# Pacing of the gathers in a four-layer graph network: a wait for the gather two in front in place of a group 9 to 16 back

### Which function is being tuned?

```python
def gat_layer(x, src, dst, W, a_s, a_d, b, heads, outc):   # twice, edges plus self loops
    h = (x @ W).reshape(N, heads, outc)
    e = leaky_relu((h * a_s).sum(-1)[src] + (h * a_d).sum(-1)[dst], 0.2)
    p = exp(e - segment_max(e, dst)[dst])
    alpha = p / (segment_sum(p, dst)[dst] + 1e-16)
    return segment_sum(h[src] * alpha[:, :, None], dst).reshape(N, heads * outc) + b
def rgcn_layer(x, src, dst, edge_type, W, root, bias):      # twice
    out = x @ root + bias
    for r in range(8):
        mask = (edge_type == r)
        s = segment_sum(x[src] * mask[:, None], dst)
        out = out + (s / clip(segment_sum(mask, dst), 1.0)[:, None]) @ W[r]
    return out
x = x + gat(relu(layernorm(x)), ...)
x = x + rgcn(relu(layernorm(x)), ...)
h = relu(layernorm(x))                                      # the edge-wise mix
f = 0.1 + h * (1 - h / 5) * (h - 1)
x = x + f + segment_sum(w[:, None] * h[src] * h[dst] / (5 + 0.9 * h[src] + 0.1 * h[dst]), src)
h = relu(layernorm(x))                                      # the last layer, 90 relations
msg = einsum('ei,eio->eo', h[src], W_rel[rel_type]) * score(h[src], edge_attr, h[dst])
x = x + segment_sum(msg, dst)
```

### Which lines change?

Two helpers are new. Gathers increment two semaphores in turn, and ahead of gather s GpSimd waits until gather s - 2 has landed. Consumers wait for the count of gathers up to the end of their group on both semaphores. This is done in seven runs of gathers: in front of the sort, two parts in the first attention layer (96 and 296), the second attention layer, both relational layers and the last layer. The gathers of the mix and the scatters stay as they were. The diff, cut to the helpers and one stage (the others are changed alike):

```diff
+def two_back(engine, landing, s):
+
+    if s >= 2:
+        hold(engine, landing[s % 2], 16 * (s // 2))
+
+
+def landed(engine, landing, n):
+
+    engine.wait_ge(landing[0], 16 * ((n + 1) // 2))
+    if n > 1:
+        engine.wait_ge(landing[1], 16 * (n // 2))
...
-            gat_in = [sem(f"gat_in{n}") for n in range(T // BATCH)]
+            gat_in = [sem("gat_in0"), sem("gat_in1")]
...
                 def _(pool):
                     for s in range(T):
                         if s % QN == 0 and s >= NR * QN:
                             i = s // QN - NR
                             hold(pool, lift_ok, first[i] + subs[i])
-                        paced(pool, gat_in, s)
+                        two_back(pool, gat_in, s)
                         pool.indirect_dma_start(ring[:, s % (NR * QN), :], None, t_rel2,
                                                 bass.IndirectOffsetOnAxis(idx2[:, s:s + 1], 0)
-                                                ).then_inc(gat_in[s // BATCH], 16)
-                    all_landed(pool, gat_in, 0, T)
+                                                ).then_inc(gat_in[s % 2], 16)
+                    landed(pool, gat_in, T)
...
                         if s == 0:
-                            all_landed(pe, gat_in, QN * i, QN * i + widths[i])
+                            landed(pe, gat_in, QN * i + widths[i])
```

More of the change, by code:

```diff
@@ L910, in gnn_kernel @@
             score_ok, x_in = sem("score"), sem("x_in")
-            gat_in = [sem(f"gat_in{n}") for n in range(EARLY // BATCH)]
+            gat_in = [sem("gat_in0"), sem("gat_in1")]
             with nc.Block() as block:
@@ L927, in _ @@
                     for s in range(EARLY):
-                        paced(pool, gat_in, s)
+                        two_back(pool, gat_in, s)
                         pool.indirect_dma_start(ring1[:, s, :], None, t_gat1,
                                                 bass.IndirectOffsetOnAxis(src_i[:, s:s + 1], 0)
-                                                ).then_inc(gat_in[s // BATCH], 16)
-                    all_landed(pool, gat_in, 0, EARLY)
+                                                ).then_inc(gat_in[s % 2], 16)
+                    landed(pool, gat_in, EARLY)
                 @block.vector
@@ L1121, in _ @@
                     for s in range(EARLY, T):
-                        paced(pool, gat_in, s, EARLY)
+                        two_back(pool, gat_in, s - EARLY)
                         pool.indirect_dma_start(ring1[:, s, :], None, t_gat1,
                                                 bass.IndirectOffsetOnAxis(src_i[:, s:s + 1], 0)
-                                                ).then_inc(gat_in[s // BATCH], 16)
-                    all_landed(pool, gat_in, EARLY, T)
+                                                ).then_inc(gat_in[s % 2], 16)
+                    landed(pool, gat_in, T - EARLY)
                 @block.sync
@@ L1241, in edge_score @@
                         if c0 >= EARLY:
-                            all_landed(dve, gat_in, c0, c0 + w)
+                            landed(dve, gat_in, c0 + w - EARLY)
                         e = score[:, 0:w]
@@ L1563, in edge_score @@
                         m = S[:, 1:1 + w, M0]
-                        all_landed(dve, gat_in, c0, c0 + w)
+                        landed(dve, gat_in, c0 + w)
                         e = score[:, 0:w]
@@ L1916, in expand @@
                                                           ALU.mult))
-                                all_landed(dve, gat_in, QN * i, QN * i + w)
+                                landed(dve, gat_in, QN * i + w)
                             if e >= 2:
```

### What did one profiled run look like?

The page is one execution under the profiler, slowest core; times in us unless marked ns, Lnnn a source line. Parts: engine busy times, 40 slices in busy tenths (PEclk is TensorE's granted clock), DMA queues, the critical chain, the costliest instruction groups (busy, mean ns, idle before and its releaser), DMA issues. The chain is left out here.

```text
span 6854.0 us, 52355 instructions
## 1 busy us (share of the span) xinstructions
PE 2929.7 (43%) x12936; PEld 2255.8 (33%) x12936; DVE 3826.0 (56%) x8905; ACT 1171.9 (17%) x1912; POOL 4385.5 (64%) x3949
## 2 busy tenths in 40 slices
PE   0668899996244413234775455211111100354000
PEld 0357765553133313223665344211111100233000
DVE  1964469996666557773444688643233219688200
ACT  0035555452122213231111111000000000000000
POOL 0677126666788267735773776588888860777776
PEclk9978889997566655555665677555555555677555
DMA  0012122221011032211332122122222223322001
GB/s 28 15 31 64 53 60 66 67 67 54 9 19 19 14 79 59 59 52 52 93 93 92 48 71 69 58 44 40 30 40 38 21 30 142 95 61 57 10 7 43
DMA packets 282741, 350.59 MB, mean 51 GB/s; under 512 B 133227, under 2 KB 204141, under 8 KB 281679
## 3 DMA queue, kind: packets, MB, share of 16 engines
q1 hardware_dynamic: 112158, 295.24, 12.9%
q0 software_dynamic: 169376, 41.40, 7.6%
q10 hardware_dynamic: 910, 10.60, 0.4%
HBM read 231.06 MB, written 122.29 MB: 52 GB/s over the span
## 5 line engine op out<-in xcount | busy, mean ns | idle before, releaser
L750 POOL DMA_INDIRECT t_sort<-pay,c_pos x392 | 406.1, 1036 | 491.1 <-DVE c_pos L816 388.5
L2263 POOL DMA_INDIRECT acc<-l_rows,l_uniq x392 | 630.0, 1607 | 120.9 <-issue 118.9
L1456 POOL DMA_INDIRECT g_ring<-t_gat,idx x392 | 443.2, 1131 | 257.6 <-POOLq L119 114.3
L2304 PE MATMUL ps_l<-l_msg,l_alike 128*128 128x16 f32 x784 | 174.7, 373 | 991.0 <-DVE l_msg L2369 991.0
L2487 POOL DMA_INDIRECT l_ring<-t_last,idx x392 | 376.7, 961 | 329.4 <-ACTq L2482 209.1
L1763 POOL DMA_INDIRECT r_ring<-t_rel,idx x392 | 404.7, 1032 | 253.5 <-POOLq L119 134.4
L2249 POOL DMA_INDIRECT l_ring<-t_mix,idx x392 | 428.0, 1092 | 193.9 <-issue 117.4
L842 PE MATMUL ps_c<-plane,c_hit 128*128 128x400 f32 x1568 | 544.2, 500 | 2.2 <-ACT c_hit L768 2.2
L2039 POOL DMA_INDIRECT r_ring<-t_rel,idx x392 | 387.1, 987 | 217.3 <-issue 106.6
L2304 PEld LDWEIGHTS ps_l<-l_msg,l_alike 128*128 128x128 f32 x784 | 170.9, 330 | 994.8 <-issue 994.8
L493 POOL DMA_INDIRECT pay<-in_x,gidx x392 | 412.6, 1053 | 119.3 <-issue 110.2
(11 more groups left out here) (521 smaller groups left out, 8359.0 us busy)
## 6 DMA issues: line engine op xcount, KB each, us to landing
c_rows_d<-row_dst SPq DMA_DIRECT2D x98, 256.0 KB, 3.3
l_keys<-row_at SPq DMA_DIRECT2D x49, 512.0 KB, 3.9
l_typs<-row_typ SPq DMA_DIRECT2D x49, 512.0 KB, 3.8
g_hs<-t_gat SPq DMA_DIRECT2D x30, 660.0 KB, 4.6
acc<-r_zero SPq DMA_DIRECT2D x60, 320.0 KB
t_rel<-r_row SPq DMA_DIRECT2D x30, 640.0 KB, 3.5
r_hs<-t_rel SPq DMA_DIRECT2D x30, 640.0 KB, 4.4
d_gain<-acc SPq DMA_DIRECT2D x30, 640.0 KB, 6.0
```

The costliest lines, as they stand in the source:

```text
L750: pool.indirect_dma_start(t_sort, bass.IndirectOffsetOnAxis(pos[:, e:e + 1], 0), pay[:, e, :], None).then_inc(sent, 16)
L1456: pool.indirect_dma_start(ring[:, s % (NR * QN), :], None, t_gat2, bass.IndirectOffsetOnAxis(idx2[:, s:s + 1], 0)).then_inc(gat_in[s // BA ...
L2263: pool.indirect_dma_start(acc[r], bass.IndirectOffsetOnAxis(uniq[:, s:s + 1], 0), rows[:, (s // ES) % RR, s % ES, :], None, compute_op=ALU.add
```

### How long did it take before?

| what | before |
| --- | --- |
| median of 3 runs | 6847.9 us (6838.14 to 6850.31) |
| the profiled execution | 6855.75 us, span 6854.0 us |
| GpSimd busy | 4385.5 us (64% of the span) |
| VectorE busy, TensorE busy | 3826.0 us (56%), 2929.7 us (43%) |
| gathers of the second attention layer (L1456) | from 2403 to 2990 us |
| gathers of the first relational layer (L1763) | from 3124 to 3650 us; next stage's from 3746 us |
| gathers of the second relational layer (L2039) | from 3746 to 4254 us; next stage's from 4327 us |
| gathers, then scatters of the last layer (L2487, L2497) | from 5834 to 6334 us, to 6829 us |

### What was predicted before the run?

Gathers bound by landing plus wake add 205 us in two exposed stages, 40 in the first relational and 25 in attention layers, less some 5: +265 us, 7113 us. Predicted 7110 us, 8 in 10 between 6930 and 7220.

### Did it help?

The edit cost 11.3% of the run time.

| what | before | after |
| --- | --- | --- |
| median | 6845.8 us (6838.14 to 6850.31, 8 runs) | 7621.2 us (7607.19 to 7625.75, 8 runs) |
| ratio to before | 1 | 1.1131, 95% interval 1.1119 to 1.1143 |
| span of the profiled execution | 6854.0 us | 7612.9 us |
| GpSimd busy | 4385.5 us | 4385.9 us |

A forecast was written before the change was run, and what follows sets the result against it.

The forecast's parts named there:

- the price of one gather: Changed gather runs: one gather starts every 1.55 us instead of 1.25, about +0.3 us on each of 392 per stage.
- the slack of the stages: Attention layers have slack and pay perhaps 25 us; the gather of x is free beside a longer dense stage.
- A median landing of 2.4 us plus 0.76 us to get going, so two gathers take 3.16 us: Changed gathers: two take 2.4 + 0.76 us, so one starts every 1.58 us, taken as 1.55, in place of 1.25.
- The 0.76 us from a fulfilled wait to a running gather: Read in the sort: VectorE's c_pos ends at 1000.74 us, the indirect DMA starts at 1001.50, 0.76 us later.
- Two stages wholly exposed, the last layer and the second relational layer, 205 us: Last layer and second relational layer: added gather time lies wholly on the path, 205 us for the two.
- The first relational layer pays 40 us: First relational layer: gathers take about 610 us of a 622 us stage, last group's work behind them; costs 40 us.
- The attention layers have slack and pay 25 us: Two attention layers: slack absorbs most of the longer gathers, leaving perhaps 25 us.
- The gather of x, in front of the sort, runs free beside dense work: Gather of x: runs beside a longer dense stage, so its longer gathers cost nothing.
- The other side, a wake hidden behind the 0.30 us pause and shorter long gathers: Exposed stages: wake hidden, 784 gathers shorter by a mean 0.02 us, kernel about 6830 us; faster by over 0.2%: 0.07.

### Why was the prediction wrong?

The direction was right: slower, because GpSimd's gathers became bound by their own landing. The main cause of the measured outcome is that a wait for the gather two in front leaves room for only one round trip, from a start to its landing and on to the next start, per two gathers: 3.04 us in a calm stretch, where two starts took 2.50 before. In the last layer a gather starts every 1.81 us in place of 1.27. With four in front, and all else of the new form kept, the kernel took 6890.1 us, with three 6990.4, with two 7621.2, and 6845.8 before the change. The size was forecast as +265 us and came out as +775.

Two steps failed: the price of one gather, and the slack of the stages. Six of the seven changed runs, 1960 gathers, lie on the path. The forecast put 0.3 us on each, 588 us in all, and counted 270 us of it as paid. By the table of the stages the runs grew by 855 us, 0.44 us a gather (0.24 to 0.54 by run), and the stages paid 774 (the stages not counted here ended 15 us shorter). So of the 504 us that these terms are short, 267 are the price and 236 are slack that was not there.

- **"A median landing of 2.4 us plus 0.76 us to get going, so two gathers take 3.16 us": right for the median, wrong for the sum.** This is the first step that failed. The median distance of two starts in the last layer was 3.13 us, but the mean was 3.62. The step put the median landing for every gather, although the view that it read also gave a maximum of 8.8 us. With a wait for a group 9 to 16 back a late landing did not show in the pace of this layer (no gather started more than 4 us after the one two in front of it); with a wait for two in front it stops GpSimd. With the 512 KB loads left out that run beside the gathers of the last layer, its gathers took 635.3 us in place of 707.0.
- **The 0.76 us from a fulfilled wait to a running gather: right as a measured size (0.74 after the change), but not a property of the gather.** It was read where a wait stands with a no-operation behind it. With the no-operation left out it was 0.26 us, and the kernel took 7181.7 us: 440 of the 775 us hang on it. What is left, 332 us over the runs of before on the same chip (6849.7), is put down to the round trip and its late landings; over the whole kernel these two were not separated.
- **Two stages wholly exposed, the last layer and the second relational layer, 205 us: the stages were right, the size was not.** The last layer gained 210.9 us and the second relational layer 169.5.
- **The first relational layer pays 40 us: it paid 153.3.** Its gathers grew by 179.0 us and the stage had 26 us to give; with the no-operation left out they grew by 106.6 and the stage by 81.1, which leaves 25 as well. Slack was there, but it is a fixed amount, and what goes beyond it is paid in full.
- **The attention layers have slack and pay 25 us: they paid 240.1** (23.1, 89.8 and 127.2). This is the second step that failed, and the largest part of the missing slack: even at 0.3 us a gather their 784 gathers would have grown by 235 us. The second layer had 44 us of slack by the same reckoning (gathers +171.5, stage +127.2; with the no-operation left out +69.5 and +25.6). The first had 4 us behind its 296 gathers (+93.9 and +89.8). The forecast named no row for this slack. VectorE waited only 17.6 us for the first layer's gathers before, in two waits; such a row doesn't say how much longer the gathers could have taken.
- **The gather of x, in front of the sort, runs free beside dense work: right.** It grew by 188 us and the sort started no later.
- **The other side, a wake hidden behind the 0.30 us pause and shorter long gathers:** the first shows partly when the no-operation is left out, where gaps of 0.30 to 0.44 us stand in calm stretches, and there too the kernel was far slower than before. The second did not come: the longest gather of the last layer took 1.530 us, against 1.311 before.

The Trainium skill, "DMA: Bandwidth & Descriptors", section "Anatomy of one DMA — SWDGE (gpsimd) path", says that a small DMA issued by GpSimd costs about 2.0 us that don't depend on its size, most of it until the completion is reported. The trace agrees as far as it goes: of the gathers of the last layer whose landing the trace has, half of them or more, none landed in less than 2.2 us before or after the change, and the median was 2.4.

### What carries over to other kernels?

A wait on a transfer's own landing must leave room for the late landings, not for the median one: here a distance of two cost 11.3%, three 2.1% and four still 0.6%. Before a distance is shortened, multiply it by the pace of issue and hold that against the median landing plus the wake and against the landings beside the largest other transfers. Where such a wait will really be waited for, nothing should stand between it and the transfer that it guards: here a no-operation in that place was worth 440 us of 7621. And before a stage is said to have slack, its size should be read from a row, since what goes beyond it is paid in full.

### What did the runs show of the hardware that had not been expected?

- A no-operation between a wait and an indirect DMA is free while the wait is fulfilled early: the gap is 0.30 us with it (the gathers of before) and without it (the unchanged gathers and scatters of the mix, in the median). When GpSimd really waits, it costs 0.48 us: from the landing to the next start 0.74 us with it and 0.26 us without. Whether the no-operation itself or the late handling of the instruction behind it takes the time was not tried. The Trainium skill, "Perfetto Trace Analysis", section "DMA Instruction — SWDGE (GPSIMD)", has such an instruction decoded and pushed into a queue before its semaphores are waited for there; a gather that carries its own wait would then be prepared while it waits. The 0.26 us fit that, and in the records of the run without the no-operation the wait stands on the gather itself; no run here shows the queue.
- Loads of 512 KB that SyncE issues lengthen the landing of a gather of 128 rows when they meet: in the last layer after the change from 2.34 to 3.98 us in the median, and to more than 4 us in 30 of 60 meetings. Before the change the same loads ran beside the same gathers, and it did not show in the pace: the median of two starts was 2.50 us and none took over 4 us. Some landings were late there too (up to 8.8 us), but the wait was for gathers 9 to 16 back.
